# C11 and C22 summed by accumulating DMAs, and the indices' matmul moved among the warming matmuls

## What was changed

In the kernel before, ScalarE copies h to fa and VectorE adds g and the bias to it (C11); later ScalarE puts g and the bias into fa and VectorE adds h (C22). Now ScalarE writes each part to fa by itself: the first is stored by SyncE as before, and when that has landed the second is written to fa and sent by GpSimd with a DMA that adds to what lies in the output. S2's first half goes from GpSimd to VectorE. The adapters of super 1 are gathered between the two groups of accumulating DMAs. The indices' load is issued ahead of A12's first half on ScalarE's queue, and the indices' matmul comes after 13 warming matmuls, with 4 more behind it.

```diff
-WARM, WARM_N = 20, 256
+WARM, WARM_MORE, WARM_N = 13, 4, 256
 # SyncE
                 for j in range(HALF):
-                    sp.wait_ge(g_read, 16 * s + j + 1)
+                    sp.wait_ge(h_read, 12 * s + j + 1)
                     store(2 * s, j, fa[:, j, :], fa_stored[j])
...
                 for j in range(HALF):
-                    sp.wait_ge(h_read, 12 * s + 4 + j + 1)
+                    sp.wait_ge(g_read, 16 * s + 8 + j + 1)
                     store(2 * s + 1, HALF + j, fa[:, j, :], fa_stored[j])
 # GpSimd
-            def make_s2(i):
...
+            def add_c11(s):
+                for j in range(HALF):
+                    pool.wait_ge(fa_stored[j], (s * 3 + 1) * 16)
+                    pool.wait_ge(g_read, 16 * s + j + 1)
+                    pool.dma_start(out[2 * s, :, j * N:(j + 1) * N], fa[:, j, :], accum_op=ALU.add
+                                   ).then_inc(c11_added[j], 16)
+            def add_c22(s):
+                for j in range(HALF):
+                    pool.wait_ge(fa_stored[j], (s * 3 + 2) * 16)
+                    pool.wait_ge(h_read, 12 * s + 4 + j + 1)
+                    pool.dma_start(out[2 * s + 1, :, (HALF + j) * N:(HALF + j + 1) * N], fa[:, j, :], accum_op=ALU.add
+                                   ).then_inc(c22_added[j], 16)
...
-            pool.wait_ge(x_lo_done[S1T1], 2)
-            make_s2(0)
-            pool.wait_ge(g_read, HALF)
+            pool.wait_ge(hw_first, 2)
             diff_b(0)
+            add_c11(0)
+            for c in range(2):
+                for row in range(ROWS):
+                    gather_a(1, c, row)
+            add_c22(0)
             for s in range(1, SUPERS):
-                for c in range(2):
-                    for row in range(ROWS):
-                        gather_a(s, c, row)
                 gather_b(s, 0)
                 gather_b(s, 1)
                 diff_b(s)
+                add_c11(s)
+                if s + 1 < SUPERS:
+                    for c in range(2):
+                        for row in range(ROWS):
+                            gather_a(s + 1, c, row)
+                add_c22(s)
 # ScalarE
+            def f1(s):
+                for j in range(HALF):
+                    act.wait_ge(fa_stored[j], (s * 3 + 1) * 16)
+                    biased(s, j, fa, 16 * s + j + 1, j)
             def f3(s):
                 for j in range(HALF):
-                    act.wait_ge(fa_stored[j], (s * 3 + 1) * 16)
+                    act.wait_ge(c11_added[j], (s + 1) * 16)
                     biased(s, j, fa, 16 * s + 8 + j + 1, HALF + j)
+            def f4(s):
+                for j in range(HALF):
+                    act.wait_ge(fa_stored[j], (s * 3 + 2) * 16)
+                    act.wait_ge(h_done, 12 * s + 4 + j + 1)
+                    nc.scalar.activation(fa[:, j, :], h[j][:], ACT.Copy).then_inc(h_read, 1)
             def c21(s):
                 for j in range(HALF):
-                    act.wait_ge(fa_stored[j], (s * 3 + 2) * 16)
+                    act.wait_ge(c22_added[j], (s + 1) * 16)
                     biased(s, j, fa, 16 * s + 12 + j + 1, HALF + j)
+            act.dma_start(idx_sb[:], idx).then_inc(idx_loaded, 16)
             act.dma_start(a12(0)[:, FIRST], w[0, HALF, :, FIRST]).then_inc(w_first_loaded, 16)
-            act.dma_start(idx_sb[:], idx).then_inc(idx_loaded, 16)
...
             high_w(S1T1, PAIRS[0])
-            fh(0, 0)
             act.wait_ge(t1_done, 1)
             high_x(0, S1T1, PAIRS[0])
+            fh(0, 0)
...
             h_first(0, 1)
+            act.wait_ge(bias_loaded, 16)
+            f1(0)
             act.wait_ge(s2_done, 1)
             high_w(S2T2, PAIRS[0])
...
                 high_x(0, S4B22, PAIRS[i])
+                if i == 0:
+                    f4(0)
             c21(0)
 # ScalarE, super 1
                 b_sign(s, 1)
+                f1(s)
                 hs_high(s, 1)
...
                 f3(s)
-                for k in PAIRS:
-                    high_x(s, S4B22, k)
+                high_x(s, S4B22, PAIRS[0])
+                f4(s)
+                high_x(s, S4B22, PAIRS[1])
                 c21(s)
 # VectorE: c11(s) and c22(s) and their calls are gone
-            dve.wait_ge(bias_loaded, 16)
-            c11(0)
             add_h(0, 1)
+            make_s2(0)
             make_t2(0, 0)
 # TensorE
-            for _ in range(WARM):
-                nc.tensor.matmul(g[3][:, 0:WARM_N], ones[:, 0:P], ones, start=True, stop=True)
+            warm_up(WARM)
             pe.wait_ge(idx_made, 1)
             nc.tensor.matmul(IDX_ALL, nc.const_aps.tensor(1.0, (1, P), F32), idx_f[:], start=True, stop=True
                              ).then_inc(idx_spread, 1)
+            warm_up(WARM_MORE)
```

More of the change, by code:

```diff
@@ L135, in lora_linear_kernel @@
         fa_stored = [sem(f"fa_stored{j}") for j in range(HALF)]
+        c11_added = [sem(f"c11_added{j}") for j in range(HALF)]
+        c22_added = [sem(f"c22_added{j}") for j in range(HALF)]
         fb_stored = [sem(f"fb_stored{j}") for j in range(HALF)]
@@ L293, in _ @@
                 sp.wait_ge(fa_stored[j], SUPERS * 3 * 16)
+                sp.wait_ge(c11_added[j], SUPERS * 16)
+                sp.wait_ge(c22_added[j], SUPERS * 16)
                 sp.wait_ge(fb_stored[j], SUPERS * 16 + (16 if j == HALF - 1 else 0))
@@ L473, in _ @@
             high_w(S3T3, PAIRS[0])
-            act.wait_ge(bias_loaded, 16)
             f2(0)
@@ L569, in make_s2 @@
                 dve.wait_ge(w_lo_done[A11B11], 2 * i + 2)
-                dve.wait_ge(s2_done, i)
                 nc.vector.tensor_tensor(a11(PAIRS[i]), a21(PAIRS[i]), a11(PAIRS[i]), ALU.subtract).then_inc(s2_done, 1)
@@ L646, in hs_low @@
                                             hs[rows, c, tokens].bitcast(F32), ALU.subtract).then_inc(hs_lo_done, 1)
[L648 to L659, removed]
             def c12(s, j, tokens=ALL):
@@ L746, in _ @@
                 low_w(A22T4, PAIRS[i])
-            c22(0)
             for k in PAIRS:
@@ L766, in _ @@
                     low_x(s, S1T1, k)
-                c11(s)
                 split_b(s, 1)
@@ L781, in _ @@
                     low_x(s, A22T4, k)
-                c22(s)
                 for k in PAIRS:
@@ L870, in _, with warm_up @@
             ones = nc.const_aps.tensor(1.0, (P, WARM_N), BF16)
-            for _ in range(WARM):
-                nc.tensor.matmul(g[3][:, 0:WARM_N], ones[:, 0:P], ones, start=True, stop=True)
+            def warm_up(count):
+                for _ in range(count):
+                    nc.tensor.matmul(g[3][:, 0:WARM_N], ones[:, 0:P], ones, start=True, stop=True)
+            warm_up(WARM)
             pe.wait_ge(idx_made, 1)
```

## The program it belongs to

```python
def reference(x, mapping, W, b, lora_As, lora_Bs):   # x: (8, 256, 1024)
    base_out = einsum('bti,oi->bto', x, W) + b        # W: (1024, 1024)
    A, Bm = lora_As[mapping], lora_Bs[mapping]        # (8, 1024, 16), (8, 16, 1024)
    lora_h = einsum('bti,bir->btr', x, A)
    return x + base_out + einsum('btr,bro->bto', lora_h, Bm) * 2
```

## Baseline

| | before |
|---|---|
| time, median of 3 runs | 179.46 us (179.21 to 180.0) |
| profiled execution, its own time | 179.62 us |
| span of that execution | 177.7 us |
| TensorE busy | 173.7 us (98%) |
| VectorE busy | 113.3 us (64%) |
| ScalarE busy | 73.1 us (41%) |
| GpSimd busy | 27.2 us (15%) |
| chain that ended last | TensorE 88%, VectorE 6%, issue 3%, ScalarE 1% |

### Profiler output for the unedited kernel

The page is one execution under the profiler, slowest core; times in us unless marked ns, Lnnn a source line. Parts: engine busy times, 40 slices in busy tenths (PEclk is TensorE's granted clock), DMA queues, the critical chain, the costliest instruction groups (busy, mean ns, idle before and its releaser), DMA issues.

```text
span 177.7 us, 2284 instructions
## 1 busy us (share of the span) xinstructions
PE 173.7 (98%) x854; PEld 139.0 (78%) x854; DVE 113.3 (64%) x140; ACT 73.1 (41%) x95; POOL 27.2 (15%) x30
## 2 busy tenths in 40 slices
PE   8999999999999999999999999999999999999992
PEld 5787787687888888888888768888888888888881
DVE  4999887999999999902481258299930393620023
ACT  3247628424459976271422040842311646226000
POOL 1367331188400030000012200000000000000000
PEclk9999999999999999999999999999999999999998
DMA  5999996062201632888079100023000000604106
GB/s 174 319 398 389 385 384 199 2 236 63 59 0 30 207 118 86 240 327 295 0 256 282 56 0 4 0 95 141 0 0 0 6 0 0 238 0 182 58 0 236
DMA packets 12925, 24.27 MB, mean 137 GB/s; under 512 B 1650, under 2 KB 2162, under 8 KB 12914
## 3 DMA queue, kind: packets, MB, share of 16 engines
q1 hardware_dynamic: 11664, 20.72, 33.2%
q0 software_dynamic: 960, 3.15, 5.4%
q10 hardware_dynamic: 290, 0.26, 0.6%
HBM read 15.73 MB, written 8.39 MB: 136 GB/s over the span
## 4 chain that ended last, share of the span: by engine, by line
PE 88%; DVE 6%; issue 3%; ACT 1%; DVEq 0%
PE g L797 16%; PE g L801 16%; PE g L793 16%; PE h L793 10%; PE h L801 10%; PE h L797 10%; PE g L865 3%; PE h L806 3%; PE g L872 2%; DVE w_lo L546 2%; DVE fa L652 1%; PE g L806 1%; DVE x_lo L557 1%; DVE x_sb L601 1%; DVE x_sb L592 1%
## 5 line engine op out<-in xcount | busy, mean ns | idle before, releaser
L377 ACT ACTIVATE x_hi<-x_sb 128x1024 fp32r<-128x1024 f32 (+1 forms) x31 | 29.8, 961 | 43.3 <-PE h L793 12.6
L557 DVE TENSOR_TENSOR x_lo<-x_sb,x_hi 128x1024 fp32r<-128x1024 f32 (+1 forms) x20 | 21.3, 1066 | 18.2 <-ACT x_hi L377 16.7
L793 PE MATMUL g<-x_hi,w_hi 128*128 128x512 f32 x96 | 31.0, 392 | 0.0
L801 PE MATMUL g<-x_hi,w_lo 128*128 128x512 f32 x96 | 30.8, 390 | 0.0
L557 DVE TENSOR_TENSOR x_over<-x_sb,x_hi 128x1024 fp32r<-128x1024 f32 x12 | 14.7, 1222 | 14.7 <-ACT x_hi L377 14.7
L793 PEld LDWEIGHTS g<-x_hi,w_hi 128*128 128x128 f32 x96 | 17.9, 188 | 4.6 <-issue 0.8
L797 PE MATMUL g<-x_lo,w_hi 128*128 128x512 f32 x64 | 21.0, 392 | 0.1
L801 PEld LDWEIGHTS g<-x_hi,w_lo 128*128 128x128 f32 x96 | 18.0, 188 | 3.8
L793 PE MATMUL h<-x_hi,w_hi 128*128 128x512 f32 x64 | 20.4, 394 | 0.0
L797 PE MATMUL h<-x_lo,w_hi 128*128 128x512 f32 x64 | 20.0, 389 | 0.0
L801 PE MATMUL h<-x_hi,w_lo 128*128 128x512 f32 x64 | 20.0, 389 | 0.0
(11 more groups left out here) (75 smaller groups left out, 237.6 us busy)
## 6 DMA issues: line engine op xcount, KB each, us to landing
x_sb<-x SPq DMA_DIRECT2D x32, 256.0 KB, 5.3
out<-fa SPq DMA_DIRECT2D x24, 256.0 KB, 2.1
w_raw<-w SPq DMA_DIRECT2D x15, 256.0 KB, 7.9
out<-fb SPq DMA_DIRECT2D x7, 256.0 KB, 2.0
w_raw<-w ACTq DMA_DIRECT2D x1, 128.0 KB, 3.4
w_raw<-w SPq DMA_DIRECT2D x1, 128.0 KB, 3.3
a_raw<-lora_a,a_at POOLq DMA_INDIRECT x8, 5.0
out<-fb SPq DMA_DIRECT2D x1, 128.0 KB, 1.9
```

The lines of the kernel that those rows point to most:

```text
L377: nc.scalar.activation(x_high(s, p, k), x_source(p, k), ACT.Copy).then_inc(x_hi_done[p], 1)
L557: nc.vector.tensor_tensor(x_low(s, p, k), x_source(p, k), x_high(s, p, k).bitcast(F32), ALU.subtract).then_inc(x_lo_done[p], 1)
L793: return nc.tensor.matmul(bank[j][:], w_high(p, k)[:, j * P:(j + 1) * P], x_high(s, p, k), start=start, stop=False, skip_group_check=p in ...
L801: return nc.tensor.matmul(bank[j][:], w_low(p, k)[:, j * P:(j + 1) * P], x_high(s, p, k), start=False, stop=(k == HALF - 1), skip_group_ch ...
```

## A guess before measuring

TensorE was taken to bound the kernel, busy 173.7 of 177.7 us. The sum was 179.46 - 0.25 (start) - 0.4 (super 0) = 178.8 us, expected between 177.9 and 180.4; chances 0.36 faster, 0.40 within 0.5%, 0.24 slower.

## Measured

New time over old: 1.003, so close to no change.

The changed kernel takes 179.9 us (median of 22 executions, 178.97 to 181.59), the kernel before 179.38 us in the same series (178.91 to 180.09). The ratio is 1.003, with a 95% interval of 1.0016 to 1.0044: it is slower by about half a microsecond. The executions of the changed kernel lie much further apart, over 2.6 us instead of 1.2 us, and the one that was traced is the fastest of them, 178.97 us with a span of 177.1 us. So its trace shows what the change gains, and not what it costs. The traced execution of the kernel before, 179.62 us, lies above its median, so the pair of traces also makes the gain look larger than the medians would.

The account below looks back on a forecast made before the run.

Parts of the forecast that it names:

- TensorE bounds the kernel and only two places count: Whole kernel: TensorE is busy 173.7 of 177.7 us, so the change can gain only at the start and in super 0.
- Super 0 gains 0.4 us: Super 0, 28 to 46 us: VectorE gets ahead by 1.5 us, more than TensorE's 0.52 us wait for x_lo; gain 0.4 us.
- The accumulating DMAs are off the path: Super 1: fa is wanted again 9 us after ScalarE's reads, for a store (2.1), a copy and an unpriced accumulating DMA.
- The start gains 0.25 us: Before the first product: three fewer warming matmuls free about 0.66 us, but A12's first half is issued some 0.4 us later.
- half rate as the way to end slower: First product: a gap delays TensorE's rate, some eight more matmuls at half speed, 1.6 us, about 180.4 us; chance of slower 0.24.
- a wait for the indices: Warming at the start: the gap feared to delay TensorE's rate, though indices issued first should land before the thirteenth warming matmul ends.

## Review

### Why the prediction was right in its parts and wrong in the sum

The main cause of the measured slowdown is the rate at which TensorE runs its first product. The change warms TensorE with 13 and 4 matmuls, the indices' matmul between them, instead of 20 in a row, and they end before the first product's data are there. In the one of 180.78 us that was traced the rate had not risen by then, and the product's first eight or so matmuls ran at half rate; that this is so in many executions follows from their times, not from traces. Traced twice, the changed kernel started its first product at 5.44 and at 5.43 us; in the second trace the matmuls came 0.46 us apart at first instead of 0.23, which took 1.81 us, and the span was 1.8 us longer (178.9 against 177.1). Half of the twelve executions of that series lay at 180.55 to 180.83 us, the other half at 178.84 to 179.47.

That the start and its warming are to blame, and not the accumulating DMAs or the order of the loads, is shown by what was put back. The kernel before with the new start alone was slower by 0.52%, and the changed kernel with the old start was level at 0.999 (0.9976 to 1.0004). With the old order of the loads and the new warming the ratio was 1.0066 (1.0037 to 1.0096). Over all series, kernels that warm with 13 and 4 matmuls took more than 180.4 us in 27 of 58 executions, changed kernels that warm with 20 in a row in 1 of 24, and the kernel before in none of 91. Whether the smaller number of matmuls or the pause matters more, the runs don't separate.

Point by point:

- **TensorE bounds the kernel and only two places count: right.** From 66 us to the end both kernels take the same time, 108.34 us in the traces (65.83 to 174.17 before, 65.11 to 173.45 after, from the second multiplication with the adapters' rows to the last one).
- **Super 0 gains 0.4 us, since VectorE no longer makes C11: right.** The forecast set 2.73 us of sums taken off VectorE against 1.22 us for the half of S2 put on it, which took 1.23. TensorE's wait of 0.52 us for x_lo, a low part of x, is gone and the stretch around it took 38.42 us instead of 38.82. The time shows less of it: with all but the start changed the kernel was faster by 0.1%, about 0.2 us, and the interval reaches 0.4 us only at its edge.
- **The accumulating DMAs are off the path: right.** They land in 6.9 us, more than a store's 3.1, and hold ScalarE up for 6.4 us in super 0, but that time is free there. The forecast had looked at super 1 alone, where nothing waits for them.
- **The start gains 0.25 us: the step that failed.** The sum took the start of the first product for all that the start decides. Warming matmuls were counted as time to be saved, 0.66 us for three of them, when what they buy is the rate of the matmuls behind them: in the second trace that rate cost 1.81 us. The first product does start 0.21 us earlier in the pair of traces, but that this is so near to the forecast is partly luck: with the old start it began at 5.65 us in the kernel before and at 4.86 in the changed kernel, so one pair of traces can't measure a fifth of a microsecond here. A part of an earlier start is also lost again at 16 us, where TensorE then waits for the loads of x; the sum had no term for that. The forecast named half rate as the way to end slower, with eight more matmuls at half rate and about 180.4 us, and this is what the second trace shows, eight at 180.78 us. It stood as a rival and not in the sum, though it needs no unlucky order of loads, only a pause of the kind that the change itself makes, in an execution whose rate has not yet risen.
- **Where that pause lies was partly misjudged.** The forecast feared a wait for the indices. With their load issued first there is none; the pause comes behind the last warming matmul, until the first half of A12, the block of W in the first product, is in: 0.80 and 0.24 us in the two traces of the changed kernel. A12's load was issued 0.56 us later than before, where the forecast had 0.4. With A12 issued first again the pause moved to the indices, 0.73 us, and the kernel was slowest, ratio 1.0066. With 20 warming matmuls in a row and the indices still loaded first it was 1.0012 (0.9987 to 1.0038).

A second cost was seen in one trace: with the new start alone, A12's first half landed at 5.7 us in an execution of 180.08 us, and the first product began at 6.34 us at full rate. How often this happens in the changed kernel stays open: the executions of its first series lie all the way from 178.97 to 181.59 us, and only the fastest of them was traced. So how the half microsecond of that series divides between half rate and a late A12 is not shown. How much warming is enough stays open too: one of twelve executions was late, at 181.4 us, both with 20 matmuls in a row and the indices loaded first and with 13 and 8.

### What to carry to other kernels

Warming matmuls are not idle time to be cut to the arrival of the data: they decide the rate of the first real product, so a shorter or interrupted warming can cost more than the time it frees (here 1.8 us between two traced executions of one kernel, for the 0.25 us that were hoped for). Where a start gains little in the one trace at hand, look at the spread of the executions and trace one from the other end before believing it. Work taken off an engine counts only as far as the wait it causes: 2.73 us of sums taken off VectorE, with 1.23 us put on it, were worth the 0.4 us that TensorE had waited there.

### What the runs showed of the hardware

- The rise of TensorE's rate moves from execution to execution of one kernel. Twenty warming matmuls of 256 columns took 4.43 us in one trace and 3.84 in another. Behind 13 of them and the indices' matmul, the last four took 0.62 us in one trace, 0.86 in another and 1.03 in two: in the first the rate had risen, in the second it rose among them, in the last two it had not. The Trainium skill, "TensorE: Matmul & The Clock Gate", Part 1, names two levels, 1.2 and 2.4 GHz, and says of the slow matmuls at the start that "the same kernel measures 6, 11, or 14 cold-MMs". The traces agree in kind: hardly any of the first product's matmuls were at half rate in one execution of the changed kernel and about eight in the other.
- What a pause costs depended on whether the rate had risen before it. Where the last four warming matmuls took 0.62 and 0.86 us, TensorE then stood still for 0.80 and 1.32 us and the product ran at full rate at once. Where they took 1.03 us, a pause of 0.24 us behind them, or of 0.73 us at the indices, went with a product at half rate for eight and for six or seven matmuls.
- The granted clock in the profile was 1.00 in stretches where matmuls came at half rate. The distance between their starts is the better witness.
- Issued first on ScalarE's queue, the 32 bytes of the indices were there 1.2 us after their issue (0.74 us to the cast at 1.98 us, with the new start alone); issued second, behind 128 KB, after 3.0 us (1.18 to 4.20, with the old order put back).
